# Attention products in 32-wide array tiles, a compact weighted sum, and new orders, in a fused perceiver layer

**Trace summary.** One profiled execution on the slowest core, in us unless ns is written; L12 is line 12 of the kernel. 1 busy time (PEld: TensorE's weight loads), 2 busy tenths in 40 slices (PEclk: granted clock), 3 DMA queues, 4 the chain that ended last, 5 costly groups with the idle time before them and its releaser, 6 DMA issues.

```text
span 1926.6 us, 59181 instructions
## 1 busy us (share of the span) xinstructions
PE 1792.3 (93%) x18918; PEld 1415.0 (73%) x18918; DVE 1646.9 (85%) x4066; ACT 1372.6 (71%) x4078; POOL 1180.0 (61%) x1019
## 2 busy tenths in 40 slices
PE   4688999999999999999999999999999999999975
PEld 3466777877777787777778777777877777788753
DVE  4478898899889889999988999988889998988963
ACT  2376777788777778787777888777778877777742
POOL 3465666667656666675656667665666766666622
PEclk8789999999999999999999999999999999999987
DMA  6011001110100101001011101101010010001000
GB/s 234 28 32 32 26 19 31 34 33 27 33 30 11 33 30 33 27 33 33 8 33 30 33 27 33 33 8 32 30 33 27 33 33 16 25 30 34 5 3 6
DMA packets 40601, 61.00 MB, mean 32 GB/s; under 512 B 8928, under 2 KB 18016, under 8 KB 40032
## 3 DMA queue, kind: packets, MB, share of 16 engines
q1 hardware_dynamic: 40544, 60.26, 10.0%
HBM read 55.78 MB, written 4.46 MB: 31 GB/s over the span
## 4 chain that ended last, share of the span: by engine, by line
PE 66%; DVE 16%; issue 7%; ACT 7%; SPq 1%; DVEq 1%; POOL 1%; DMA 1%; POOLq 0%; ACTq 0%
PE psum L1219 58%; PE psum L1409 4%; DVE nmax L1015 4%; ACT arg L801 3%; DVE arg L1084 2%; DVE fmx L1081 2%; DVE fsum L1090 2%; PE psum L1433 1%; PE psum L1286 1%; SPq L479 1%; DVE om L1034 1%; DVE ks_lo L999 1%; ACT pf L779 1%; ACT ps_hi L777 1%; DVE st L937 1%
## 5 line engine op out<-in xcount | busy, mean ns | idle before, releaser
L644 POOL TENSOR_TENSOR ps_lo<-pf,ps_hi 128x1024 f16<-128x1024 f32 x128 | 286.8, 2241 | 91.2 <-ACT pf L779 91.0
L665 POOL TENSOR_TENSOR arg<-arg,fsum 128x1024 f32<-128x1024 f32 x128 | 257.0, 2008 | 117.8 <-DVE fsum L1092 117.8
L801 ACT ACTIVATE arg<-psum,fmx 128x64 f32<-128x64 f32 x1024 | 315.3, 413 | 3.2 <-DVE arg L1084 3.2
L801 ACT ACTIVATION_READ_ACCUMULATOR arg<-psum,fmx 128x1 f32 x1024 | 278.9, 307 | 0.0
L635 POOL TENSOR_TENSOR cs_lo<-ctx_in,cs_hi 128x512 f16<-128x512 f32 x128 | 148.8, 1163 | 100.3 <-ACT cs_hi L749 100.3
L758 ACT ACTIVATE ks_hi<-psum,bkc 128x256 f16<-128x256 f32 x256 | 115.7, 538 | 120.1 <-PE psum L1219 120.1
L820 ACT COPY featT<-psum 128x512 f32<-128x512 f32 x256 | 150.3, 653 | 13.4 <-PE psum L1409 12.0
L1015 DVE TENSOR_REDUCE nmax<-psum 128x4 bf16<-128x1024 f32 x128 | 155.5, 1215 | 4.5 <-PE psum L1219 3.6
L1219 PE MATMUL psum<-featT 128*128 128x128 f32 x1024 | 144.7, 285 | 2.7 <-ACT featT L820 2.5
L777 ACT ACTIVATE ps_hi<-psum 128x1024 f16<-128x1024 f32 x128 | 140.6, 1098 | 8.1 <-PE psum L1219 7.0
L1219 PE MATMUL psum<-cs_hi,WK_hi 128*128 128x256 f16 x512 | 141.4, 276 | 2.2 <-POOL cs_lo L635 2.2
(11 more groups left out here) (276 smaller groups left out, 6425.5 us busy)
## 6 DMA issues: line engine op xcount, KB each, us to landing
ctx_in<-in_ctx SPq DMA_DIRECT2D x128, 256.0 KB, 3.1
kv_last<-kv_last_scratch SPq DMA_DIRECT2D x128, 64.0 KB, 1.9
x_in<-in_x SPq DMA_DIRECT2D x32, 128.0 KB, 2.1
out<-y_out SPq DMA_DIRECT2D x32, 128.0 KB, 1.7
arg<-in_aWq SPq DMA_DIRECT2D x1, 1024.0 KB, 4.9
featT<-in_aWk SPq DMA_DIRECT2D x1, 1024.0 KB, 7.0
ctx_in<-in_aWv SPq DMA_DIRECT2D x1, 1024.0 KB, 7.2
arg<-in_aWo SPq DMA_DIRECT2D x1, 1024.0 KB, 9.2
```

What stands on the lines that cost most here:

```text
L644: g.tensor_tensor(ps[1][:, b % 2], pf[:, b % 2], ps[0][:, b % 2], ALU.subtract)\
L665: g.tensor_tensor(f, f, fsum[:, c, 1].rearrange("p h s -> p (h s)").unsqueeze(2) .to_broadcast([P, 16, HD]), ALU.mult).then_inc(*pool_at[" ...
L801: last = s.activation(arg[:, c, h, 1], bank("F", c)[:, h * HD:(h + 1) * HD], ACT.Exp, bias=fmx[:, c, 1, h:h + 1], scale=-1.0, accum_out=fs ...
```

**Old kernel.**

| | us |
|---|---|
| median of 3 runs (1931.81 to 1933.93) | 1932.15 |
| profiled execution, own time | 1928.35 |
| its span | 1926.6 |
| TensorE (PE) busy, 18918 matmuls | 1792.3 (93%) |
| VectorE (DVE) busy | 1646.9 (85%) |
| ScalarE (ACT) busy | 1372.6 (71%) |
| GpSimd (POOL) busy | 1180.0 (61%) |
| mean granted TensorE clock, of 1 | 0.976 |

**Task.**

```python
# stage 1, on the normalized x; q, k, v have 16 heads of 16
attn = softmax(q @ k.T / 4); x = x + (attn @ v) @ Wo.T + bo
# stage 2, on the normalized x
f = concat(softmax(q @ Kq), softmax(-q @ Kq))      # 128 features a head, both for q and k
qf, kf = maximum(f_q, 1e-12), maximum(f_k, 1e-12)
o = qf @ cumsum(kf * v) / (qf @ cumsum(kf) + 1e-12); x = x + o @ Wo
# stage 3, on the normalized x: slots
h = gelu([x, slot_mean] @ w1.T + b1); logits = (h @ w2.T + b2) / (abs(tau) + 0.1)
alpha = softmax over the 8 largest logits
slots = GRU(alpha.T @ x / alpha.sum, slot_init); x = x + (alpha @ (slots @ wv + bv)) @ wo.T + bo
```

**Patch.**

- Second attention: scores are computed for each head and batch row as 32 x 32 blocks, in four column tiles of the array (128 rows by 32 columns); the mask is 256 wide for eight heads. The values use 32 x 32 array tiles, one for each batch row and head of four, 68 columns wide.
- First attention's weighted sum: for each head its own matmul of 32 queries by 17 columns in a column tile, 96 a batch row in place of 24. ScalarE copies the 68 columns to SBUF; the masks and the split of the result go. The merge (C1) is 16 single-precision matmuls of 72 columns in column tiles.
- The exponential of the first attention is written a second time in place in PSUM, and VectorE, not GpSimd, subtracts the high part from it.
- The clamp of the features is done by GpSimd for half of them and by VectorE as it evacuates the transposes for the other half. Those evacuations leave ScalarE.
- The three normalizations are applied on ScalarE, with a shift from GpSimd; some small operations of stage 3 are fused or moved; a GRU buffer is doubled.
- The orders of all engines and the bank table are new, SyncE has a list of its own, and the offsets go from -2..3 to -1..4.

```diff
@@ weighted sum, PE
-                    for j in range(NQ):
-                        p = [[ps[n][:, b % 2, j % 2, m * 256 + j // 2 * P:m * 256 + (j // 2 + 1) * P] for n in range(2)]
-                             for m in range(2)]
-                        w = [[vs[n][:, b, m, j, :] for n in range(2)] for m in range(2)]
-                        last = split_product(out[:, j * 65:(j + 1) * 65],
-                                             [(p[m][0], p[m][1], w[m][0], w[m][1]) for m in range(2)])
+                    for j in range(NQ):
+                        for m in range(2):
+                            for lo_p, lo_v in ((0, 0), (0, 1), (1, 0)):
+                                for h in range(4):
+                                    lo, cols = m * 256 + j // 2 * P + SQ * h, slice(h * (DK + 1), (h + 1) * (DK + 1))
+                                    last = mm(out[SQ * h:SQ * (h + 1), j * (DK + 1):(j + 1) * (DK + 1)],
+                                              ps[lo_p][:, b % 2, j % 2, lo:lo + SQ], vs[lo_v][:, b, m, j, cols],
+                                              m == lo_p == lo_v == 0, m == 1 and lo_p == 1)
@@ merge C1, PE
-                    for b in range(BT):
-                        for n in range(2):
-                            last = mm(out[:, 0:D + 2 * H], collapse[:, b], oms[n][:, b], b == n == 0,
-                                      n == 1 and b == BT - 1)
+                    w = NQ * (DK + 2)
+                    for h in range(4):
+                        for b in range(BT):
+                            last = mm(out[SQ * b:SQ * (b + 1), h * w:(h + 1) * w], ident[:, SQ * h:SQ * (h + 1)],
+                                      om[:, b].rearrange("p j d -> p (j d)"), True, True)
@@ scores AT, PE
-                    for h in range(4):
-                        last = mm(out[:, h * P:(h + 1) * P], featT[:, c + 1, i, h],
-                                  featT[:, c, i, h], True, True)
+                    for h in range(8):
+                        for b in range(BT):
+                            rows_ = slice(SQ * b, SQ * (b + 1))
+                            last = mm(out[rows_, h * SQ:(h + 1) * SQ], featT[:, 2 * n + 1, h // 4, h % 4, rows_],
+                                      featT[:, 2 * n, h // 4, h % 4, rows_], True, True)
@@ values AV, PE
-                    for h in range(4):
-                        lo = (4 * g4 + h) * (HD + 1)
-                        last = mm(out[:, h * 96:(h + 1) * 96], at_m[:, g4 % 2, h], v1[:, lo:lo + 96], True, True)
+                    for g in range(4):
+                        for b in (2 * p, 2 * p + 1):
+                            for c in range(4):
+                                rows_, h = slice(SQ * b, SQ * (b + 1)), 4 * g + c
+                                lo = b % 2 * 512 + g * AVW
+                                last = mm(out[SQ * c:SQ * (c + 1), lo:lo + AVW], at_m[rows_, h],
+                                          v1[rows_, h * (HD + 1):h * (HD + 1) + AVW], True, True)
@@ exponential, ACT, and its low part
-                    s.activation(pf[:, b % 2].rearrange("p k n -> p (k n)"), bank("ST", b), ACT.Exp)\
+                    act.wait_ge(*act_at["S1"].after(t, "ph", b))
+                    s.activation(bank("ST", b), bank("ST", b), ACT.Exp)\
                      .then_inc(*act_at["S1"].step("pf", b))
-                    g.tensor_tensor(ps[1][:, b % 2], pf[:, b % 2], ps[0][:, b % 2], ALU.subtract)\
+                    v.tensor_tensor(ps[1][:, b % 2].rearrange("p k n -> p (k n)"), bank("ST", b),
+                                    ps[0][:, b % 2].rearrange("p k n -> p (k n)"), ALU.subtract)\
                      .then_inc(*dve_at["S1"].step("plo", b))
@@ evacuation of the weighted sum
-                    v.tensor_tensor(om[:, b % 2, 0:D].rearrange("p (j d) -> p j d", j=NQ), o4[:, :, 0:64],
-                                    mo.unsqueeze(1).to_broadcast([P, NQ, 64]), ALU.mult)\
...
-                    s.copy(oms[0][:, b], om[:, b % 2]).then_inc(*act_at["S1"].step("ohi", b))
+                    s.copy(om[:, b, :, 0:DK + 1], bank("PV", b)[:, 0:NQ * (DK + 1)].rearrange("p (j d) -> p j d", j=NQ))\
+                     .then_inc(*act_at["S1"].step("o", b))
@@ clamp
-                    v.tensor_scalar(fl, fl, FEAT_EPS, None, ALU.max).then_inc(*at.step("clamp", c))
+                    if kind == "N":
...
+                        g.tensor_scalar(f, f, FEAT_EPS, None, ALU.max).then_inc(*pool_at["S2"].step("clamp", c))
...
+                    v.tensor_scalar(featT[:, c, i].rearrange("p h n -> p (h n)"), bank("T", c, i), FEAT_EPS, None, ALU.max)\
+                     .then_inc(*dve_at["S2"].step("feat", c, i))
@@ causal mask, DVE
-                    v.tensor_tensor(at_m[:, g4 % 2],
-                                    bank("AT", g4).rearrange("p (h n) -> p h n", h=4),
-                                    mask_c[:].unsqueeze(1).to_broadcast([P, 4, P]), ALU.mult)\
+                    v.tensor_tensor(at_m[:, 8 * n:8 * n + 8], bank("AT", n)[:, 0:8 * SQ].rearrange("p (h q) -> p h q", h=8),
+                                    causal[:].unsqueeze(1).to_broadcast([P, 8, SQ]), ALU.mult)\
@@ normalization
-                v.tensor_scalar(dst, src, mv[:, n, 0:1], rstd[:, n:n + 1], ALU.subtract, ALU.mult)\
+                s.activation(dst, src, ACT.Identity, bias=shift[:, n:n + 1], scale=rstd[:, n:n + 1])\
```

More of the change, by code:

```diff
@@ L85 @@
     "pool": {
[L86 to L89, removed]
+        "P0": ["rstd", "shift"], "P2": ["qlo"], "P3": ["bdlo"], "P4": ["xres"],
+        "CS": ["clo"], "C1": ["wv"], "C1e": ["sum"],
+        "L2a": ["rstd", "shift"], "N": ["norm", "clamp"], "M": ["norm"],
+        "3a": ["x2b"], "3x": ["rstd", "shift"], "3h": ["v", "w"], "3S": ["d"],
     },
@@ L117 @@
-    """,
-}
-AHEAD = 2
-BEHIND = 3
+        P0@1 C1 C1e 3a@-2 P2@1 CS.0@1 P3@1 L2a 3h.0@-2 CS.1@1 3h.1@-2 CS.2@1 3S.0@-2 3S.1@-2 CS.3@1 N.1
+        3x@-1 N.0 P4@1 M.3 M.2
+    """,
+    "sp": """
+        LX LC.2 LC.0 SO@-4 LC.1 LK LC.3
+    """,
+}
+AHEAD = 1
+BEHIND = 4
 def stage_of(kind):
@@ L168, in banks_of, with last_reader @@
     first = BANKS[".".join([kind, *(str(x) for x in args)])]
-    return range(first, first + (2 if kind in ("A", "ST") else 1))
+    return range(first, first + (2 if kind in ("A", "ST", "AV") else 1))
+def last_reader(kind, args):
+    if kind == "T" and args[0] >= 2:
+        return "dve", "feat"
+    return LAST_READER[kind]
 class Tile:
@@ L258, in bass_perceiver_layer @@
         mask_c = sb("mask_c", [P, P])
-        half = sb("half", [P, 1])
+        causal = sb("causal", [P, SQ])
         bq4c = sb("bq4c", [P, KD])
@@ L399, in bank_read @@
                         break
-            return [at_of[LAST_READER[kind][0]][stage_of(kind)].after(t, LAST_READER[kind][1], *args)
-                    for (kind, args), t in waits.items()]
+            counts = []
+            for (kind, args), t in waits.items():
+                engine, step = last_reader(kind, args)
+                counts.append(at_of[engine][stage_of(kind)].after(t, step, *args))
+            return counts
         feature_loads = [(w2q32, a["aWq"]), (w2k32, a["aWk"])]
@@ L445, in bass_perceiver_layer @@
             (b2r[:], a["fb2"].partition_broadcast(P)),
-            (wo232, a["aWo"]),
+            *[(wo232.rearrange("p (n c e) d -> p n c e d", n=2, c=2)[64 * g2:64 * (g2 + 1), n, :, e],
+               a["aWo"][64 * e:64 * (e + 1), 4 * n + 2 * g2:4 * n + 2 * g2 + 2])
+              for n in range(2) for g2 in range(2) for e in range(2)],
             (wih32, a["fwih"]),
@@ L516, in store, with run @@
                 sp.dma_start(a["out"][t.times(1)], y_out[:]).then_inc(out_st, 16)
-            first = Tile(None, 0)
+            def run(item, t):
+                kind, arg_, off = item
+                if kind == "SO":
+                    store(t)
+                elif kind == "LC":
+                    load_ctx(t, *arg_)
+                elif kind == "LK":
+                    load_kv(t)
+                elif kind == "LX" and not t.first:
+                    load_x(t)
             sp.wait_ge(prep["act"], ACT_PREP)
             sp.wait_ge(prep["dve"], WV2_DONE)
-            for b in range(BT):
[L522 to L543, removed]
+            turns("sp", sp, run)
             sp.wait_ge(out_st, 16 * tiles)
@@ L595, in before, with norm_factors @@
                 assert n[0] == POOL_PREP, n[0]
[L597 to L603, removed]
-                pool.wait_ge(*dve_at[stage].after(t, "eps"))
+            def norm_factors(stage, t, n):
+                pool.wait_ge(*dve_at[stage].after(t, "neg"))
                 g.tensor_tensor(rstd[:, n:n + 1], vareps[:, n:n + 1], half[:], ALU.pow)\
-                 .then_inc(*pool_at[stage].step(name))
+                 .then_inc(*pool_at[stage].step("rstd"))
+                pool.wait_ge(*pool_at[stage].after(t, "rstd"))
+                g.tensor_tensor(shift[:, n:n + 1], negmean[:, n:n + 1], rstd[:, n:n + 1], ALU.mult)\
```

(81 more changed lines are left out.)

321 lines of the change are left out of this document (150 added, 171 removed), and 4 rows, old and new, of the table STEPS.

**Predicted.** The prediction took TensorE (busy 93%) and VectorE (85%) as near their limit in a tile of about 60 us. It expected 2 to 3 us a tile, some 80 us of 1932 us: 1850 us, range 1720 to 2000 us.

**After the run.** The kernel now needs 19.4% more time.

| | before | after |
|---|---|---|
| median, us (range) | 1931.98 (1928.47 to 1933.93) | 2306.89 (2299.63 to 2308.88) |
| ratio, 95% interval | | 1.1936 (1.1904 to 1.1968) |
| profiled execution, us; its span | 1928.35; 1926.6 | 2305.41; 2303.7 |
| TensorE busy, us; matmuls | 1792.3; 18918 | 1836.9; 35046 |
| TensorE idle, us (span less busy) | 134.3 | 466.8 |

The kernel became 19.4% slower. Of the 377.1 us that the span grew, 332.5 us are new idle time of TensorE; its busy time grew by 44.6 us only.

The account below looks back on a forecast made before the run.

Parts of the forecast that it names:

- TensorE bounds the tile: Whole loop: TensorE is near its limit, busy 93% of the span, with 66% of the chain of waits.
- The three products cost 10.8 us a tile: Weighted sum 2.96 us, second attention's scores with a short product about 4, values 3.84; TensorE gets 1 to 4 us.
- the 4 and the 9 us: Time a tile forecast for the three products as 32-wide tiles: about 4 us overlapping four deep, 9 two deep.
- The sum: All engines' gains together: 2 to 3 us a tile, some 80 us of 1932 us, giving 1850 us.
- VectorE falls slightly: On VectorE about 264 us of clamp and masks go, at most 262 us of subtractions and evacuations come; normalization leaves.
- GpSimd loses its largest job: On GpSimd, its largest job goes; no size was given.
- The strongest way to be slower: Weighted sum's 384 narrow matmuls a tile keep 31 ns each, 11.9 us for 2.96; about 2100 us; slower overall 0.28.

**Why the prediction was wrong.**

The prediction was 1850 us, 1720 to 2000; the kernel took 2306.89 us.

**The main cause is TensorE's instruction supply.** Array packing raised the matmuls of a tile from 591 to 1095, each with its weight load. In the kernel before, the loop's instructions stay where TensorE holds them; now they are fetched again in every turn, and instruction traffic went from 0.56 to 5.23 MB. TensorE stood still for 270.5 us, in 137 places, while it waited for nothing that the profile shows: 77.5 us at the head of the loop and 178.9 us inside the bursts of narrow matmuls, which use up 124 to 128 matmuls and their loads in about 2 us, while they go on again, each time behind a packet of 16 KB of instructions, only 4.3 to 4.4 us from one restart to the next (read in one turn). It also ran about 25% of the span, not 5%, at half clock, some 488 us more, which costs at most 244 us (an estimate from the mean clocks of 0.976 and 0.874).

Two runs carry this. With all four products put back to wide matmuls (three of four blocks of the scores, values and merge left out), and everything else of the change kept, traffic fell to 0.56 MB, the stops went, and the time was 1983.11 us: 324 of the 375 us came back. With the kernel before made longer by cutting wide products (831 matmuls, none narrow), the traffic rose to 4.47 MB and the time from 1932 to 2065.75 us. That run stops only at the head of the loop.

The Trainium skill (Runtime: NRT & Kernel Launch, Instruction fetch mechanics) says that instructions come in blocks of 16 KiB, that crossing a block is "mostly hidden", and that a taken branch to a block that isn't held stops the engine until it is fetched. The block agrees (5.23 MB in 319 packets is 16.4 KB each), and so does the branch: a stop of 2.7 to 4.2 us at the loop's head in three turns. That crossing a block is hidden agrees for the wide products (in the run with none narrow, 831 matmuls a turn, the stop at the head is the only one) and not for the narrow ones: their bursts broke off for 1.9 to 2.7 us in mid-loop.

**Point by point.**

- *TensorE bounds the tile.* Right in before, and still so after, but by waiting for its instructions: its busy share fell from 93% to 80% of the span.
- *The three products cost 10.8 us a tile; if the narrow tiles overlap four deep they need about 4 us, if two deep about 9, and TensorE gets 1 to 4 us.* The overlap came true, and the 1 to 4 us too; the 4 and the 9 us have no working and bracket what was measured. Without the stops, the weighted sum takes four times 0.85 us, the scores 1.47 us and the values 1.35 and 0.84 us (a part of them at half clock): 7.1 us. So 3.7 us a tile are won, all of it in the second attention; the weighted sum, whose wide matmuls were already only 31 ns apart, loses a little.
- *The sum: 2 to 3 us a tile won, some 80 us.* This is the step that failed. It went from the products' gain straight to the time: it said that the products become four times as many instructions and put the supply of these at nothing, without a reason. They are 504 more matmuls and as many more weight loads a tile. The missing term, 8.5 us of stops a tile and the half clock, was larger than the whole gain: the span grew by 11.8 us a tile.
- *VectorE falls slightly, GpSimd loses its largest job.* Right: 1646.9 to 1578.4 us and 1180.0 to 969.0 us. It didn't decide the time: of the chain of waits after, 14% lies on VectorE and 1% on GpSimd. TensorE's wait for VectorE's nmax rose from 26.6 to 37.2 us.
- *The strongest way to be slower: narrow matmuls don't overlap, each keeps its 31 ns, and the time is about 2100 us.* Slower came true by another mechanism, so this rival was right only by luck. The 96 narrow matmuls of a batch row start 9 ns apart (0.85 us for all). The Trainium skill (TensorEngine Tiling (Array Packing), Instruction Overhead) gives each matmul a fixed overhead of about 60 cycles; no spacing in these bursts shows it added to each narrow matmul.

**What stays open.** With everything wide, the changed kernel is still 52 us slower than before. In some of its turns the clock falls to half behind its wide scores (single-precision matmuls of 32 moving columns) while TensorE is busy throughout, and the same 131 matmuls take 13.63 us in place of 8.90; by the mean clocks this costs at most some 55 us. The orders also bring a wait of 54.7 us for the scaled keys that before lacked. How the 52 us divide, and whether the new orders gain or lose by themselves, wasn't separated. Nor was the change run with narrow products and a loop short enough to stay resident, so whether the 3.7 us a tile would reach the time isn't shown. The limit itself is only bracketed: a loop with 591 matmuls and as many loads stays, one with 807 doesn't, other instructions of TensorE not counted.

**What to carry to other kernels.**

Before splitting matmuls into array tiles inside a loop, count TensorE's instructions a turn, loads included; an overlap that hides the narrow matmuls' time doesn't hide their fetching, and the better they overlap, the sooner a burst runs out of instructions (here after 124 to 128 matmuls). In the profile look at the bytes of the instruction queue and at the idle time put down to "issue": an instruction traffic that grows with the number of turns, together with stops in which nothing is waited for, is a loop that doesn't stay resident. Pack where it pays (here the second attention's single-precision products), and leave wide what is already spaced at 31 ns (here the weighted sum).

**What the hardware showed that was not expected.**

- The step in cost: at 591 matmuls a turn the instruction traffic was 0.56 MB, at 807, 831 and 879 it was 4.4 to 4.9 MB, and the time was about 7% or more above that of the kernel before, whether the added matmuls were narrow or not.
- How the loop is fetched matters as much as how much: 193 wide matmuls ran on for 20.95 us without a stop, and narrow ones stopped after 124 and 128 in about 2 us, 4.3 to 4.4 us from one restart to the next.
- A stop costs twice: after a stop of 3.7 to 4.2 us TensorE came back at 0.50 to 0.54 of its clock for some microseconds.
- The clock can also fall with no stop at all: behind 32 single-precision records of 32 moving columns (3.64 us) it went to 0.50, with TensorE busy throughout.
- Column tiles of 128 rows by 32 columns overlap well, weight loads included: four start within 25 to 35 ns, in the time of one wide matmul of the same product (31 ns).
- Single-precision 128 x 32 x 128 matmuls with 32 moving columns take 114 ns for each record (32 in 3.64 us), the narrow ones 11.5 ns (128 in 1.47 us), at a granted clock of 0.96 and 1.00. With 128 moving columns, four times as many, it was 121 ns (8 in 0.97 us, at 1.00).
